# Attention outputs turned by sixteen identity products ahead of a shorter output projection, and image chunk 7 summed on TensorE

### What is the reference?

```python
h = patches(x) @ W.T + b + pos_embd              # 36 image tokens
h = concatenate([h, txt], axis=1)                # 68 tokens
def attn(x):                                     # 16 heads of 16 dimensions
    q, k = l2norm(...), l2norm(...)
    alpha, beta = sigmoid(x @ Wg.T + bg), sigmoid(x @ Wb.T + bb)
    def step(S, inp):                            # one token after the other
        Sk = einsum('bhij,bhj->bhi', S, k_t)
        S = a * (S - b * Sk[..., :, None] * k_t[..., None, :]) + b * v_t[..., :, None] * k_t[..., None, :]
        o = einsum('bhij,bhj->bhi', S, q_t)
        return (S, o)
    return out @ Wout.T
h = h + attn(layernorm(h))
h = h + ffn(layernorm(h))    # 8 experts, the best 2 weighted by softmax, and a shared gated expert
```

### What does the change do?

Instead of the masked, four times wider outputs, the plain outputs (128 partitions x 8 rows x steps) are kept in `o_lane`. Sixteen products with 32 columns of the identity move each batch entry's 32 partitions, for each of 4 rows of a group, to another quarter of the partitions, so that a quarter holds one row of all batch entries' tokens: `o_heads` has 128 partitions x 2 turns x tokens. ScalarE copies that out of PSUM, and the projection needs two products for each block of 128 features instead of eight. The mask constants, VectorE's lane products and three of every four ScalarE copies go; the projection weights are 256 KB instead of 1024 KB. Image chunk 7 is summed on TensorE with chunks 4 to 6, no longer on VectorE. On TensorE six down products instead of five stand ahead of the text part, and one more stands between the turn and the projection. The image residual and what follows it stand one or two places earlier in VectorE's program, ScalarE's and GpSimd's plans are changed, and the last read of the text tile waits for the state, not for VectorE's product of it.

```diff
+QUADS = P // QUAD
+TURNS = ROWS // QUADS
...
-FIRST_DOWN = (4, 5, 0, 6, 1, 7, 2, 3, E)
-DOWN_BEFORE = 5
+FIRST_DOWN = (4, 5, 0, 6, 1, 2, 3, 7, E)
+DOWN_BEFORE = 6
...
-SUMS = (((0, 4), (4, 7)), ((0, 4),))
+SUMS = (((0, 4), (4, 8)), ((0, 4),))
...
-WARM_SUMS, WARM_OUT, WARM_NORM = 14, 14, 5
+WARM_SUMS, WARM_OUT, WARM_TURN, WARM_NORM = 14, 14, 3, 5
...
-PREPARE_PLAN = (1, 3, 3, 2, 2, 2, 1, 1, 0)
-
-ACT_PLAN = (0, 1, 0, 3, 5, 2, 1, 1)
-POOL_PLAN = (4, 3, 1, 0, 0, 1, 0, 0)
+PREPARE_PLAN = (1, 3, 3, 2, 2, 2, 1, 1, 2)
+
+ACT_PLAN = (2, 1, 1, 3, 4, 2, 1, 1)
+POOL_PLAN = (2, 3, 1, 0, 0, 1, 0, 0)
...
+            def heads_turned(i):
+
+                pe.wait_ge(act_sums, SUM0[i] + len(SUMS[i]))
+                pe.wait_ge(dve_o, OLAST0[i] + CHUNKS[i] - SUM_END[i])
+                by_turn = bank[4][:, 0:TURNS * TOK[i]].rearrange("p (q b t) -> p q b t", q=TURNS, b=B)
+                rows = o_lane[i][:].rearrange("p (q r) t -> p q r t", r=QUADS)
+                for b in range(B):
+                    for r in range(QUADS):
+                        mm = pe.matmul(by_turn[r * QUAD:(r + 1) * QUAD, :, b], ident[:, b * QUAD:(b + 1) * QUAD],
+                                       rows[:, :, r], start=True, stop=True)
+                mm.then_inc(pe_turned, 1)
+
             def attention_out(i):
 
                 t = TOK[i]
-                pe.wait_ge(act_sums, SUM0[i] + len(SUMS[i]))
-                pe.wait_ge(dve_olane, OLAST0[i] + CHUNKS[i] - SUM_END[i])
+                pe.wait_ge(act_turned, i + 1)
                 if i == 0:
                     pe.wait_ge(ld_out, 16)
                 for blk in range(KD):
                     matmuls(bank[7][:, blk * t:(blk + 1) * t],
-                            [(wo[:, r, blk * P:(blk + 1) * P], o_lane[i][:, r].rearrange("p b t -> p (b t)"))
-                             for r in range(ROWS)], pe_wout if blk == KD - 1 else None)
+                            [(wo[:, n, blk * P:(blk + 1) * P], o_heads[i][:, n]) for n in range(TURNS)],
+                            pe_wout if blk == KD - 1 else None)
...
             output_sums(0, 1)
             warm(WARM_OUT)
+            heads_turned(0)
+            warm(WARM_TURN)
             attention_out(0)
...
             for n in range(DOWN_BEFORE):
                 down(n)
+            heads_turned(1)
+            down(DOWN_BEFORE)
             attention_out(1)
-            for n in range(DOWN_BEFORE, E):
+            for n in range(DOWN_BEFORE + 1, E):
                 down(n)
...
-                for batch in range(B):
-                    ins = act.activation(
-                        o_lane[i][:, :, batch, a * C:b * C].rearrange("p r (n c) -> p n r c", c=C),
-                        bank[4][:, 0:(b - a) * ROWS * C].rearrange("p (n r c) -> p n r c", r=ROWS, c=C), ACT.Copy,
-                        scale=batch_of[:, batch:batch + 1])
-                ins.then_inc(act_sums, 1)
+                act.activation(o_lane[i][:, :, a * C:b * C].rearrange("p r (n c) -> p n r c", c=C),
+                               bank[4][:, 0:(b - a) * ROWS * C].rearrange("p (n r c) -> p n r c", r=ROWS, c=C),
+                               ACT.Copy).then_inc(act_sums, 1)
+
+            def heads_turned(i):
+                act.wait_ge(pe_turned, i + 1)
+                act.activation(o_heads[i][:], bank[4][:, 0:TURNS * TOK[i]].rearrange("p (q t) -> p q t", q=TURNS),
+                               ACT.Copy).then_inc(act_turned, 1)
...
-            sums(0, 1)
-            todo = [lambda: squares(1, 0), lambda: deviations(0), lambda: hidden(0), lambda: hidden(1),
+            todo = [lambda: sums(0, 1), lambda: heads_turned(0), lambda: squares(1, 0), lambda: deviations(0), lambda: hidden(0), lambda: hidden(1),
                     lambda: route_tanh(0), *(lambda e=e: hidden(e) for e in range(2, E + 1)), lambda: sums(1, 0)]
...
-                    pool.wait_ge(dve_prod, g)
+                    if g < sum(CHUNKS) - 1:
+                        pool.wait_ge(dve_prod, g)
+                    else:
+                        pool.wait_ge(dve_S, g + 1)
...
-            def lanes(i, c):
...
+                dve.wait_ge(pool_read, READS * (CHUNK0[i] + c + 1))
+                dve.tensor_reduce(o_lane[i][:, :, c * C:(c + 1) * C], read[:, c].rearrange("p x r c -> p r c x"), AX.X,
+                                  ALU.add).then_inc(dve_o, 1)
...
-            spread([lambda: outputs(0, 7), lambda: lanes(0, 7), lambda: outputs(0, 8),
-                    lambda: lanes(0, 8)],
-                   [(0, 8, 1), (0, 8, 3), (1, 0, 0), (1, 0, 0)])
+            gaps[1][0][0].append(lambda: outputs(0, 8))
...
-            spread(parts, [(1, 1, 3), (1, 2, 0), (1, 2, 3), (1, 3, 0), (1, 3, 1), (1, 3, 2)]
-                   + ([(1, 3, 3)] * 3 + [(1, 3, 4)] * 4 + sorted(free(1, 4) * 3))[:len(parts) - 6])
+            spread(parts, [(1, 1, 2), (1, 1, 4), (1, 2, 1), (1, 2, 4), (1, 3, 0), (1, 3, 1)]
+                   + ([(1, 3, 2)] * 3 + [(1, 3, 3)] * 4 + sorted(free(1, 4) * 3))[:len(parts) - 6])
```

More of the change, by code:

```diff
@@ L72 @@
 C_GATE = C_IOTA + E
-C_BATCH = C_GATE + 2
-CONSTS = C_BATCH + B
+CONSTS = C_GATE + 2
 PIECES = 3
@@ L154, in fused_block @@
         wq = wq_room[:].rearrange("p (k d) -> p k d", k=KD)
-        wo = sb("wo", [P, ROWS, D])
+        wo = sb("wo", [P, TURNS, D])
         wr = sb("wr", [P, KD, E + 1])
@@ L165, in fused_block @@
         heads_of = cst[:, C_HEADS:C_IDENT].rearrange("p (k h) -> p k h", k=KD)
-        batch_of = cst[:, C_BATCH:C_BATCH + B]
         h = per_tile("h", lambda i: [P, KD, TOK[i]])
@@ L223, in fused_block @@
         read = sb("read", [P, max(CHUNKS), DH + C, ROWS, C])
-        o_last = sb("o_last", [P, 2, ROWS, C])
-        o_lane = per_tile("o_lane", lambda i: [P, ROWS, B, STEPS[i]])
+        o_lane = per_tile("o_lane", lambda i: [P, ROWS, STEPS[i]])
+        o_heads = per_tile("o_heads", lambda i: [P, TURNS, TOK[i]])
         lg = per_tile("lg", lambda i: [SUB[i], PARTS[i], E + 1])
@@ L291, in fused_block @@
             for n in ("k_stored", "q_stored", "v_stored", "k_in", "q_in", "v_in", "out_stored"))
-        (pe_patch, pe_mean, pe_var, pe_rstd, pe_k, pe_q, pe_gate, pe_v, pe_n2, pe_kk, pe_qk, pe_lane_rstd, pe_sums, pe_wout,
+        (pe_patch, pe_mean, pe_var, pe_rstd, pe_k, pe_q, pe_gate, pe_v, pe_n2, pe_kk, pe_qk, pe_lane_rstd, pe_sums, pe_turned, pe_wout,
          pe_router, pe_up, pe_down, pe_last_down, pe_h1) = (
             sem(n) for n in ("pe_patch", "pe_mean", "pe_var", "pe_rstd", "pe_k", "pe_q", "pe_gate", "pe_v", "pe_n2",
-                             "pe_kk", "pe_qk", "pe_lane_rstd", "pe_sums", "pe_wout", "pe_router", "pe_up", "pe_down",
+                             "pe_kk", "pe_qk", "pe_lane_rstd", "pe_sums", "pe_turned", "pe_wout", "pe_router", "pe_up", "pe_down",
                              "pe_last_down", "pe_h1"))
         (act_sq, act_rstd, act_k, act_q, act_v, act_ksq, act_qsq, act_lane_rstd, act_guard, act_tanh, act_gate, act_neg,
-         act_decay, act_sums, act_t9, act_hs, act_h1) = (
+         act_decay, act_sums, act_turned, act_t9, act_hs, act_h1) = (
             sem(n) for n in ("act_sq", "act_rstd", "act_k", "act_q", "act_v", "act_ksq", "act_qsq", "act_lane_rstd",
-                             "act_guard", "act_tanh", "act_gate", "act_neg", "act_decay", "act_sums", "act_t9",
+                             "act_guard", "act_tanh", "act_gate", "act_neg", "act_decay", "act_sums", "act_turned", "act_t9",
                              "act_hs", "act_h1"))
@@ L308, in fused_block @@
          dve_first, dve_A, dve_xk, dve_solve, dve_X, dve_PQ, dve_prod, dve_w, dve_terms, dve_S, dve_o,
-         dve_olane, dve_h1, dve_lg, dve_z9, dve_route, dve_comb, dve_hprod, dve_hw, dve_out, dve_scaled, dve_acc) = (
+         dve_h1, dve_lg, dve_z9, dve_route, dve_comb, dve_hprod, dve_hw, dve_out, dve_scaled, dve_acc) = (
             sem(n) for n in ("dve_const", "dve_h", "dve_xc", "dve_vare", "dve_x2", "dve_kkp", "dve_n2", "dve_z",
@@ L312, in fused_block @@
                              "dve_X", "dve_PQ", "dve_prod", "dve_w", "dve_terms", "dve_S", "dve_o",
-                             "dve_olane", "dve_h1", "dve_lg", "dve_z9", "dve_route", "dve_comb", "dve_hprod", "dve_hw",
+                             "dve_h1", "dve_lg", "dve_z9", "dve_route", "dve_comb", "dve_hprod", "dve_hw",
                              "dve_out", "dve_scaled", "dve_acc"))
@@ L553, in output_sums @@
                 pe.wait_ge(pool_read, READS * (CHUNK0[i] + b))
-                if n or i:
+                if n:
                     pe.wait_ge(act_sums, SUM0[i] + n)
+                elif i:
+                    pe.wait_ge(act_turned, i)
                 matmuls(bank[4][:, 0:(b - a) * ROWS * C].rearrange("p (n x) -> p n x", n=b - a),
@@ L637, in last_up @@
                         pe.wait_ge(dve_hprod, 1)
-                        pe.wait_ge(act_sums, SUM0[1] + len(SUMS[1]))
                 else:
@@ L1461, in _ @@
             for c, (at, gap) in OUTPUTS_AT.items():
```

(10 more changed lines are left out.)

### What does the profiler show before the change?

One profiled execution on the slowest core, in us unless ns is written; L12 is line 12 of the kernel. 1 busy time (PEld: TensorE's weight loads), 2 busy tenths in 40 slices (PEclk: granted clock), 3 DMA queues, 4 the chain that ended last, 5 costly groups with the idle time before them and its releaser, 6 DMA issues.

```text
span 141.8 us, 2513 instructions; the slowest of 8 cores (137.4 to 141.8 us)
## 1 busy us (share of the span) xinstructions
PE 101.7 (72%) x902; PEld 95.7 (67%) x902; DVE 99.7 (70%) x229; ACT 30.4 (21%) x91; POOL 68.4 (48%) x125
## 2 busy tenths in 40 slices
PE   7867967042000059989899669999983999999992
PEld 7855956021000059979798559999873999989981
DVE  0013671799999999999999799989999211175252
ACT  3001343320011021521420325252300001052200
POOL 3000240998769988799459992442893000100000
PEclk9999999755555555999999995699997579999999
DMA  4992519473799899100000000014000000100001
GB/s 87 197 285 96 104 12 224 72 194 71 194 268 282 271 357 365 49 0 0 0 5 0 0 2 0 0 35 158 0 0 0 5 0 0 42 0 5 0 0 37
DMA packets 10679, 12.11 MB, mean 85 GB/s; under 512 B 6956, under 2 KB 9132, under 8 KB 10284
## 3 DMA queue, kind: packets, MB, share of 16 engines
q1 hardware_dynamic: 9548, 10.58, 26.6%
q10 hardware_dynamic: 1120, 1.39, 3.6%
HBM read 10.70 MB, written 1.27 MB: 84 GB/s over the span
## 4 chain that ended last, share of the span: by engine, by line
DVE 46%; PE 29%; issue 14%; DMA 5%; ACT 2%; POOL 2%; SPq 1%; DVEq 0%; ACTq 0%; POOLq 0%
PE bank L445 25%; DVE S L1278 8%; DVE prod L1256 7%; DVE W L1262 6%; DMA patch_room<-w_patch 5%; DVE o_last L1226 5%; DVE terms L1271 4%; PE bank L626 3%; DVE dve_room L344 2%; DVE X L351 2%; DVE o_lane L1233 1%; DVE x L1122 1%; DVE newt L1160 1%; PE bank L685 1%; SPq L371 1%
## 5 line engine op out<-in xcount | busy, mean ns | idle before, releaser
L1025 POOL TENSOR_TENSOR read<-S,qdec 128x256 f32<-128x256 f32 x32 | 23.1, 732 | 12.8 <-DVE terms L1271 8.8
L445 PE MATMUL bank<-read,cst 128*128 128x128 f32 (+1 forms) x120 | 16.9, 310 | 17.0 <-POOL read L1033 17.0
L445 PEld LDWEIGHTS bank<-read,cst 128*128 128x128 f32 x120 | 16.5, 225 | 17.5 <-issue 16.6
L925 POOL TENSOR_TENSOR rstd<-vare,minus_half 72x2 f32<-72x2 f32 (+1 forms) x4 | 2.5, 632 | 28.5 <-DVE vare L1117 28.5
L675 PE MATMUL bank<-mean_w 128*128 128x128 f32 x94 | 13.4, 305 | 1.1 <-DVE mean_w L1090 1.1
L1256 DVE TENSOR_TENSOR prod<-S,X 128x512 f32<-128x512 f32 x16 | 13.5, 846 | 0.4
L675 PEld LDWEIGHTS bank<-mean_w 128*128 128x128 f32 x94 | 12.7, 218 | 1.1 <-DVE mean_w L1090 1.1
L445 PE MATMUL bank<-x,wu 128*128 128x144 f32 (+1 forms) x80 | 13.3, 331 | 0.3 <-DVE patch_room L1396 0.3
L445 PEld LDWEIGHTS bank<-x,wu 128*128 128x128 f32 x80 | 12.9, 235 | 0.6 <-DVE patch_room L1396 0.5
L1271 DVE TENSOR_TENSOR terms<-W,kend 128x512 f32<-128x512 f32 x16 | 13.0, 810 | 0.2
L1278 DVE TENSOR_REDUCE S<-terms 128x128 f32<-128x640 f32 x16 | 13.0, 811 | 0.1
(11 more groups left out here) (124 smaller groups left out, 186.1 us busy)
## 6 DMA issues: line engine op xcount, KB each, us to landing
wu<-w_up SPq DMA_DIRECT2D x1, 2048.0 KB, 14.9
wd<-w_down SPq DMA_DIRECT2D x1, 2048.0 KB, 20.8
wo<-w_out SPq DMA_DIRECT2D x1, 1024.0 KB, 8.5
wq_room<-comb_d SPq DMA_DIRECT2D x1, 648.0 KB, 4.5
patch_room<-w_patch ACTq DMA_DIRECT2D x2, 256.0 KB, 5.2
wsu<-w_shared_up SPq DMA_DIRECT2D x1, 512.0 KB, 15.4
patch_room<-patches SPq DMA_DIRECT2D x3, 144.0 KB, 5.6
kin<-k_d SPq DMA_DIRECT2D x1, 384.0 KB, 4.4
```

Of the source, the lines that this page charges most:

```text
L445: mm = pe.matmul(dst, l, r, start=(n == 0), stop=(n == len(pairs) - 1))
L1025: pool.tensor_tensor(read[:, c, dims], S[:, g, :, dims].rearrange("p r j -> p j r").unsqueeze(3) .to_broadcast([P, half, ROWS, C]), qdec[i ...
```

### How long did it take before?

| what | value |
|---|---|
| median of three runs (lowest, highest) | 142.79 us (142.48, 143.31) |
| the profiled execution's own time | 143.64 us |
| its span on the slowest core | 141.8 us |
| spans of the eight cores | 137.4 to 141.8 us |
| busy: TensorE products, VectorE, GpSimd, ScalarE | 72%, 70%, 48%, 21% |
| chain that ended last, by engine | VectorE 46%, TensorE 29%, issue 14%, DMA 5% |
| granted clock 69.0 to 79.0 us (image projection) | 1.00 |
| granted clock 84.6 to 92.6 us (image up products) | 0.58 |
| granted clock 99.0 to 109.5 us (last chunks) | 0.95 |
| granted clock 109.5 to 116.0 us (text projection) | 0.56 |
| granted clock 116.0 to 120.4 us (down products) | 1.00 |

### Did it help?

Change in run time: -3.2%.

The changed kernel takes 138.62 us (median of four runs, 138.02 to 139.25) against 143.05 us for the kernel before (median of four, 142.48 to 144.43). The ratio is 0.9677, 95% interval 0.9594 to 0.976: it is 4.4 us faster. In some executions one die of the chip ran at a lower clock; ratios leave those out, so from here on the time of an experiment is its ratio times the median of the kernel before that ran with it, 142.62 or 142.43 us. By that measure the whole change takes 138.0 us (0.9677 x 142.62).

What follows compares the result with a forecast made beforehand. Bounds: nearly full VectorE during the recurrence, with the image residual waiting for TensorE, and the end chain from last output reduction over text projection to down products. 142.8 - 5 + 1 = 138.8; predicted 138.9 us, between 136.5 and 142.0.

Steps and rivals of the forecast that it cites:

- a shorter end of the text side: From last output reduction over text projection to remaining down products: 9.5 us become 4.6 us, 4.9 us less.
- -5 us on the text side: Text tile's end: 4.9 us from projection and down products plus 1.5 us of lane products, -6.4 us, taken as -5.
- +1 us on the image side: Image tile: later summing and residual, VectorE's 1.6 us saving lost in a wait, and about 1 us more.
- some 1.6 us or less: Text tile's turn: 32 narrow instructions at about 50 ns each, by a row of 80 columns.
- The doubt that the stretch may again run at the low clock: End of the text side: the low clock might return, so -5 us was taken instead of -6.4.
- the image summing starts 3 us later: Image summing on TensorE: chunk 7's read finishes at 65.6 us, so summing that began at 62.54 begins some 3 us later.
- the image residual comes 1.2 us later: Image tile, after summing, warm products, turn, copy and short projection: residual at about 76.5 us instead of 75.3.
- VectorE's savings are lost in a wait: Image side: ScalarE holds the next negated values behind the turn, so VectorE's 1.6 us saving on output and lanes is lost.
- The step that said the summing takes 4.6 us: Image summing on TensorE: it takes 4.6 us instead of 4.7 at most.
- The strongest way to the other side: Idle time before image summing drops TensorE's clock: some 5 us lost, text gives 4, about 143.8 us; slower by over 0.5%: 0.09.

### Why was the prediction right?

It said 138.9 us, and 138.62 us were measured (138.02 to 139.25), against 143.05 us before. Experiments are given here as their ratio to the kernel before times its median of 142.6 us; the whole change takes 138.0 us by that measure, 4.6 us less. The prediction's main mechanism, a shorter end of the text side, was right. That the number came so near is in part luck: it summed -5 us on the text side and +1 us on the image side, where the experiments show -6.0 and +1.4 us, and the loss on the image side had another cause than the one it gave.

- **The main cause is the end of the text side.** After the last chunk nothing but TensorE's products and VectorE's output reductions stood between the recurrence and the text tile's feed-forward part, and the change shortened both. With the text tile alone changed the kernel took 136.6 us (ratio 0.9577), 6.0 us less than before, so this side gives more than the whole change does. With 12 idle products, 2.84 us long, put ahead of the changed kernel's text projection in place of those it lost, it became 2.7 us slower.
- **The text side was summed at 6.4 us less and taken at 5.** Measured from the end of the last chunk's W reduction on VectorE to the last accumulation it is 6.8 us less on the slowest core (35.47 to 28.67), and 4.9 us less in the median core (33.55 to 28.66). The slowest core sets the time, so the sum was near and the 5 too small. Of the median core's 4.9 us, 1.3 us are the two lane products (VectorE's multiplications by the mask) that stood ahead of the last output reduction. The shorter projection, with the last lane product, gives 1.8 us: with the old order of down products kept, the text residual came 2.49 us after the last output reduction, against 4.32 us before on the cores at the high clock. The new order gives 0.9 us, and the clock the rest: the old median core needed 5.13 us there.
- **The turn was mis-sized.** The step said "some 1.6 us or less" for 32 narrow instructions at 50 ns each, from products with the same 32 columns. They took 0.65 us. The sixteen instructions behind the 50 ns (0.78 us) ran at 34.0 to 34.8 us, where the granted clock was 0.50, which this step did not take into account. It also shared out among sixteen instructions the time that one takes from start to end, 0.34 us, although they overlap: from one start to the next they are (0.78 - 0.34) / 15 = 29 ns apart, and those of the turn, with one taking 0.22 us, (0.65 - 0.22) / 31 = 14 ns.
- **The doubt that the stretch may again run at the low clock did not come true.** It was the one reason given for taking 5 us and not 6.4. TensorE's down products now end as the turn begins (2.23 us of them up to 109.77 us, the turn at 109.81 us), and the granted clock from 109.6 to 116.0 us is 1.00 where it was 0.56. With 12 idle products in the old kernel's gap of 2.3 us the old projection took 3.74 us, where it had taken 6.55 us on the slowest core, and the old kernel went from 142.6 to 140.5 us. About 2 us (0.9 to 3.5) of what the old kernel lost were thus the clock's.
- **The image side was forecast to lose about 1 us and lost 1.3 us, but not for the reason given.** The step was that the image summing starts 3 us later at an unchanged clock, that the image residual comes 1.2 us later for it, and that VectorE's savings are lost in a wait, because ScalarE holds the next negated values (an input of VectorE's next W reduction) behind the turn's copy. The later start, the order on ScalarE and the wait are in the trace: VectorE waits 2.77 us on the profiled core. But with idle products that kept the clock high the wait was 1.43 us, VectorE's savings paid for it, the residual came 14.56 us after VectorE's product of chunk 7 (14.69 us in the old kernel, 16.18 us with the whole change), and the image side took 0.3 us less than in the old kernel. The measured loss is the low clock's.
- **The step that said the summing takes 4.6 us failed.** It took 6.08 us on the profiled core and 6.36 us in the median one. The strongest way to the other side had named the reason, that the new idle time drops the clock, and it did happen, on all cores; but it cost 1.6 us in the median core, up to 2.9 us on one, and not some 5. With idle products filling the 4.9 us the clock stayed at 1.00, the summing took 4.73 us and the kernel 136.7 us. The warm products behind the summing were hardly slower (3.13 us on the chain), as the clock had risen again by then.
- **Not seen: how much moving chunk 7 costs.** The prediction took the image side as one. With chunk 7 back on VectorE and everything else kept, the kernel took 134.3 us, 3.7 us less than the whole change. What the change does to the image tile besides shortens its side by 1.7 us; the chunk's move turns that into a loss, by the later start (1.4 us) and the low clock (1.6 us).

The Trainium skill (TensorE: Matmul & The Clock Gate, section "What's actually happening") says that the array's clock is throttled by default and that activity releases it. By that rule, the trace agrees: the granted clock was 0.76 from 66.7 to 72.8 us, in the summing that followed 4.89 us of idle time, and 1.00 where idle products filled that time.

What stays open: why, in the kernel before, some cores kept the high clock through the same gap of 2.29 us (core 4: the projection's 32 instructions in 3.81 us) and others did not. The time from the image's router weights to the last W, 12.4 us before and 12.5 us after, was not tried by any run either. Nor was the changed kernel with ScalarE's copy behind the negated values, or the image tile's turn apart from the new plans and places.

### What carries over to other kernels?

Ask of each part of a change alone what it does to the path: here one part won 5 us at the end, where TensorE and VectorE follow each other with nothing beside them, and another, which took one reduction of 1.27 us from VectorE, lost 3 us because it made a hand-over between three engines start 3 us later and left TensorE idle ahead of it, about half of the loss each. Count the idle time that a new wait gives TensorE as a cost of its own: what follows it may run at the low clock, which costs time where others wait for it, and idle products that fill the gap bring that back. Take the duration of an instruction only from a stretch whose granted clock is that of the place where it will stand, and for short ones that overlap take the distance of their starts, not the busy time over their number.

### What did the runs show of the hardware?

- Products with 32 columns of weights that write in turn to the four quarters of the output partitions took 0.65 us for 32 instructions with 64 moving columns, 20 ns each, while those of the projection, with 128 columns of weights and 128 moving columns, took 131 ns each (8 instructions in 1.05 us). No run shows how much of this is the quarters and how much the smaller sizes.
- The same lane product on VectorE (128x128 out) took 0.29 us where GpSimd had nothing to do and 0.61 to 0.64 us beside its products. The Trainium skill (SBUF — State Buffer, section "Who interferes with whom") says that a VectorE instruction with two SBUF inputs contends with a GpSimd instruction that reads SBUF. By that rule, the trace agrees: 0.29 us at 109.05 us, after GpSimd's last product, and 0.64 us at 105.41 us, during its three products of 2.77 us. So the change also removed work that was slow because of its neighbour.

The timeline of the kernel before, core 0:

```profile
104.96 2.77 POOL L1042 TENSOR_TENSOR heads_room<-heads_room,wq_room 128x288 f32<-128x288 f32 x3
105.41 0.64 DVE L1233 TENSOR_TENSOR o_lane<-o_last,cst 128x128 f32<-128x128 f32 x1
...
109.05 0.29 DVE L1233 TENSOR_TENSOR o_lane<-o_last,cst 128x128 f32<-128x128 f32 x1
```
